# Query and key projections in one PSUM bank, and half of the probabilities' lower halves on VectorE

**Profile.** How to read it: one execution, slowest core, us unless ns; L and a number is a source line. 1 busy time by engine, 2 the same in 40 slices (tenths; PEclk the granted TensorE clock), 3 DMA queues, 4 the chain that set the end, 5 groups by cost and what they waited for, 6 DMA issues and landing times.

```text
span 841.4 us, 13706 instructions
## 1 busy us (share of the span) xinstructions
PE 632.4 (75%) x4488; PEld 368.3 (44%) x4488; DVE 616.1 (73%) x1211; ACT 374.0 (44%) x475; POOL 383.7 (46%) x364
## 2 busy tenths in 40 slices
PE   0540067788887888774399999999999439989997
PEld 0540044455544555453255555555554224444443
DVE  0899878466566665678658787887885689999990
ACT  0662277888888888883211211212112123333331
POOL 6945601767677676872131121111110057666641
PEclk9875579899999989988599999999999859999999
DMA  5833631122121212116220000000000001111111
GB/s 161 345 150 150 234 139 40 43 65 64 55 71 53 65 62 62 53 39 214 87 101 1 0 0 0 0 0 0 1 26 1 0 0 50 52 50 62 50 51 63
DMA packets 35828, 55.94 MB, mean 66 GB/s; under 512 B 6240, under 2 KB 20576, under 8 KB 35280
## 3 DMA queue, kind: packets, MB, share of 16 engines
q1 hardware_dynamic: 31648, 37.19, 13.8%
q0 software_dynamic: 4144, 18.29, 6.2%
HBM read 30.94 MB, written 18.22 MB: 58 GB/s over the span
## 4 chain that ended last, share of the span: by engine, by line
DVE 36%; PE 25%; issue 19%; POOL 14%; ACT 3%; DMA 2%; POOLq 1%; DVEq 0%; SPq 0%; ACTq 0%
PE PS L935 19%; POOL H L516 10%; DVE XG L1678 3%; DVE XG L1679 3%; DVE XG L1281 2%; DVE H L1285 2%; DVE mixed L1714 2%; DVE w_gu L1317 1%; POOL w_down L479 1%; DVE XG L1285 1%; DVE h_blk L1600 1%; DVE H L1296 1%; DVE XG L1290 1%; DVE XG L1288 1%; DMA xt_scratch<-H 1%
## 5 line engine op out<-in xcount | busy, mean ns | idle before, releaser
L935 PE MATMUL PS<-w_gu,mixed 128*128 128x464 f16 (+1 forms) x1152 | 229.8, 359 | 5.7 <-DVE mixed L1582 4.8
L516 POOL TENSOR_TENSOR H<-H 128x1024 f16<-128x1024 f32 x64 | 136.3, 2131 | 64.7 <-ACT H L1113 64.7
L935 PEld LDWEIGHTS PS<-w_gu,mixed 128*128 128x128 f16 x1152 | 112.2, 98 | 115.2 <-issue 8.5
L1369 DVE TENSOR_REDUCE mixed<-PS 128x2 f32<-128x1024 f32 x64 | 78.0, 1218 | 41.5 <-PE PS L754 38.8
L987 PE MATMUL PS<-w_down,qa_all 128*128 128x512 f16 (+1 forms) x352 | 105.3, 381 | 0.0
L576 POOL TENSOR_TENSOR qa_all<-qa_all,a_blk 128x512 f32<-128x512 f32 x16 | 16.9, 1057 | 156.7 <-DVE qa_all L1503 156.7
L1191 ACT ACTIVATE mixed<-PS,sc 128x464 f32<-128x464 f32 (+1 forms) x48 | 30.6, 637 | 105.1 <-PE PS L935 105.1
L1107 ACT ACTIVATE H<-PS 128x1024 f32<-128x1024 f32 x64 | 65.6, 1024 | 13.1 <-PE PS L779 11.2
L798 PEld LDWEIGHTS PS<-mixed,H 128*128 128x128 f16 x1536 | 56.7, 101 | 27.4 <-issue 23.4
L1113 ACT CAST H<-H 128x1024 f16<-128x1024 f32 x64 | 66.6, 1041 | 0.7
L987 PE MATMUL PS<-w_down,mixed 128*128 128x512 f16 (+1 forms) x176 | 66.8, 380 | 0.0
(11 more groups left out here) (185 smaller groups left out, 1231.1 us busy)
## 6 DMA issues: line engine op xcount, KB each, us to landing
H<-XG SPq DMA_DIRECT2D x192, 32.0 KB, 1.9
wt_scratch<-H SPq DMA_DIRECT2D x10, 512.0 KB, 2.7
H<-in_x SPq DMA_DIRECT2D x16, 256.0 KB, 5.2
qa_all<-in_ctx_in SPq DMA_DIRECT2D x16, 256.0 KB, 2.6
x_scratch<-H SPq DMA_DIRECT2D x16, 256.0 KB, 2.0
xt_scratch<-H SPq DMA_DIRECT2D x16, 256.0 KB, 3.2
xg<-x_scratch SPq DMA_DIRECT2D x16, 256.0 KB, 2.7
out_y<-xg SPq DMA_DIRECT2D x16, 256.0 KB, 2.0
```

The lines of the kernel that those rows point to most:

```text
L516: nc.gpsimd.tensor_tensor(p_lo[slot], p32[half], p_hi[slot], ALU.subtract).then_inc(p_lower_ready[half], 1)
L935: last = nc.tensor.matmul(PS[:, 2 * w + slot, 0:w_n], a[u][:, jt * P:(jt + 1) * P], b[:, cc:cc + w_n], start=(k == 0), stop=(k == 3 * NT - 1))
L1369: nc.vector.tensor_reduce(nmx[:, c:c + 2], PS[:, 0:2, :], AX_X, ALU.max, negate=True).then_inc(maxima_ready[half], 1)
```

**Starting point.**

| | us |
|---|---|
| median of 3 runs | 842.73 (842.56 to 843.14) |
| the profiled execution | 843.22 |
| its span in the trace | 841.4 |
| TensorE busy in the span | 632.4 |
| VectorE busy | 616.1 |
| ScalarE busy | 374.0 |
| GpSimd busy | 383.7 |

**Reference program.**

```python
def xattn(Q, K, V, Wq, bq, Wk, bk, Wv, bv, gamma):      # K = V = ctx, Q = layernorm(x)
    q = jnp.einsum('oc,bcn->bon', Wq, Q) + bq[None, :, None]     # (b, 32, 512)
    k = jnp.einsum('oc,bcn->bon', Wk, K) + bk[None, :, None]     # (b, 32, 512)
    v = jnp.einsum('oc,bcn->bon', Wv, V) + bv[None, :, None]     # (b, 64, 512)
    energy = jnp.einsum('bcn,bcm->bnm', q, k)                    # (b, 512, 512)
    attention = jax.nn.softmax(energy, axis=-1)
    return gamma * jnp.einsum('bcm,bnm->bcn', v, attention) + V

x = x + tanh(g_xattn[0]) * xattn(layernorm(x), ctx, ctx, ...)
x = x + tanh(g_ffn[0]) * ffn(layernorm(x), ...)   # quantised weights and activations, silu(gate) * up
```

**Patch.** The key projection goes to partitions 64 to 127 of the bank whose partitions 0 to 63 hold the query projection. One ScalarE and one VectorE instruction of 128 partitions then split both, in place of two of 64 partitions on each; they stand where the key's stood, after the second half's exponential and after the second row maxima. Query and key halves are taken from one buffer by partition, and all of their copies wait for the lower half. The lower half of the second half of a batch's probabilities is made by VectorE, in the next batch's turn, after its first row maxima. The instructions ahead of the loop follow suit.

```diff
@@ -161,7 +161,7 @@
             return H[:, h_at - n:h_at]
 
 
-        qk_hl = [XG[:, (8 + 2 * i) * N:(10 + 2 * i) * N].bitcast(F16) for i in range(2)]
+        qk_hl = [XG[:, (8 + i) * N:(9 + i) * N].bitcast(F16) for i in range(2)]
         p32 = [in_h(2 * N) for _ in range(2)]
         z0 = [in_h(N) for _ in range(2)]
         z = [in_h(N) for _ in range(2)]
...
@@ -392,14 +390,12 @@
 
                 n = 2 * u + b
                 if b == 0:
-                    since(sp, k_projected, ii * 2 + u + 1)
+                    since(sp, qk_lower_ready, ii * 2 + u + 1)
                 else:
                     since(sp, scores_t_ready[1], ii * 4 + n - 3)
-                r = slice(b * QK, (b + 1) * QK)
-                qh, ql, kh, kl = (qk_hl[u][r, i * N:(i + 1) * N] for i in range(4))
+                qh, ql = (qk_hl[u][b * QK:(b + 1) * QK, i * N:(i + 1) * N] for i in range(2))
+                kh, kl = (qk_hl[u][(2 + b) * QK:(3 + b) * QK, i * N:(i + 1) * N] for i in range(2))
                 for dst, parts in ((q_st[n], (qh, qh, ql)), (k_st[n], (kh, kl, kh))):
-                    if b == 0 and dst is k_st[n]:
-                        since(sp, k_lower_ready, ii * 2 + u + 1)
                     for i, part in enumerate(parts):
                         sp.dma_start(dst[i * QK:(i + 1) * QK, :], part).then_inc(qk_stacked[n], 16)
 
@@ -536,8 +532,7 @@
 
             def attention_pass(ii, ahead):
                 for n in range(4):
-                    for half in range(2):
-                        p_lower(ii, n, half)
+                    p_lower(ii, n, 0)
                     i2b, n2 = (ii, n + 2) if n < 2 else (ii + 1, n - 2)
                     if n < 2 or ahead >= 1:
                         split_max(i2b, n2)
@@ -730,14 +725,12 @@
 
             def project_k(ii, u):
                 since(pe, ctx_loaded[u], ii * 16 + 16)
-                since(pe, q_upper_ready, ii * 2 + u + 1)
-                since(pe, q_lower_ready, ii * 2 + u + 1)
-                nc.tensor.matmul(PR[0:2 * QK, :], wk2[:, :], ct[u], start=True, stop=True).then_inc(k_projected, 1)
+                nc.tensor.matmul(PR[2 * QK:4 * QK, :], wk2[:, :], ct[u], start=True, stop=True).then_inc(k_projected, 1)
 
             def project_v(ii, u, bank_of):
                 ik, uk = bank_of
-                since(pe, k_upper_ready, ik * 2 + uk + 1)
-                since(pe, k_lower_ready, ik * 2 + uk + 1)
+                since(pe, qk_upper_ready, ik * 2 + uk + 1)
+                since(pe, qk_lower_ready, ik * 2 + uk + 1)
                 for mt in range(NT):
                     last = nc.tensor.matmul(PR[:, mt * P:(mt + 1) * P], ct[u][:, mt * P:(mt + 1) * P], wv2[:, :],
                                             start=True, stop=True)
...
@@ -1077,15 +1069,10 @@
                 for b in range(2):
                     since(act, qk_stacked[2 * u + b], ii * 96)
 
-            def q_upper(ii, u):
-                since(act, q_projected, ii * 2 + u + 1)
+            def qk_upper(ii, u):
+                since(act, k_projected, ii * 2 + u + 1)
                 halves_free(ii, u)
-                nc.scalar.activation(qk_hl[u][R, 0:N], PR[R, :], ACT.Identity, bias=col[R, 4:5]).then_inc(q_upper_ready, 1)
-
-            def k_upper(ii, u):
-                since(act, k_projected, ii * 2 + u + 1)
-                nc.scalar.activation(qk_hl[u][R, 2 * N:3 * N], PR[R, :], ACT.Identity,
-                                     bias=col[R, 5:6]).then_inc(k_upper_ready, 1)
+                nc.scalar.activation(qk_hl[u][:, 0:N], PR, ACT.Identity, bias=col[:, 4:5]).then_inc(qk_upper_ready, 1)
 
             def v_upper(ii, u):
                 since(act, v_projected, ii * 2 + u + 1)
@@ -1120,8 +1107,6 @@
                     i3, u3, a3 = later(ii, u, 3)
                     i1b, n1 = (ii, n + 1) if n < 3 else (ii + 1, 0)
                     exp(ii, n, 0)
-                    if b == 0 and a2 <= ahead:
-                        q_upper(i2, u2)
                     p_upper(ii, n, 0)
                     if n < 3 or ahead >= 1:
                         rows_out(i1b, n1)
@@ -1132,7 +1117,7 @@
                             residual_start(i1, u1)
                     exp(ii, n, 1)
                     if b == 0 and a2 <= ahead:
-                        k_upper(i2, u2)
+                        qk_upper(i2, u2)
                     if b == 1 and a1 <= ahead:
                         v_upper(i1, u1)
                     p_upper(ii, n, 1)
...
@@ -1344,17 +1327,11 @@
 
 
             PR, RT = PS[:, 6, :], PS[:, 7, :]
-            R = slice(0, 2 * QK)
-
-            def q_lower(ii, u):
-                since(dve, q_upper_ready, ii * 2 + u + 1)
-                stt(qk_hl[u][R, N:2 * N], PR[R, :], col[R, 4:5], qk_hl[u][R, 0:N], ALU.add,
-                    ALU.subtract).then_inc(q_lower_ready, 1)
-
-            def k_lower(ii, u):
-                since(dve, k_upper_ready, ii * 2 + u + 1)
-                stt(qk_hl[u][R, 3 * N:4 * N], PR[R, :], col[R, 5:6], qk_hl[u][R, 2 * N:3 * N], ALU.add,
-                    ALU.subtract).then_inc(k_lower_ready, 1)
+
+            def qk_lower(ii, u):
+                since(dve, qk_upper_ready, ii * 2 + u + 1)
+                stt(qk_hl[u][:, N:2 * N], PR, col[:, 4:5], qk_hl[u][:, 0:N], ALU.add,
+                    ALU.subtract).then_inc(qk_lower_ready, 1)
 
             def v_lower(ii, u):
                 since(dve, v_upper_ready, ii * 2 + u + 1)
@@ -1386,6 +1363,13 @@
                 since(dve, z_ready[u], ii + 1)
                 t = ii * 2 + u
                 stt(X[:, bass.ds(t * N, N)], RT, T1G, z[u], ALU.mult, ALU.add).then_inc(x1_ready[u], 1)
+
+            def p_lower(ii, n, half):
+                g = ii * 4 + n
+                slot = 2 * (n % 2) + half
+                since(dve, p_upper_ready[half], g + 1)
+                since(dve, pv_done[half], g - 1)
+                tt(p_lo[slot], p32[half], p_hi[slot], ALU.subtract).then_inc(p_lower_ready[half], 1)
 
             def stats_x1(ii, u):
                 t = ii * 2 + u
@@ -1408,16 +1392,16 @@
                         since(dve, x1_ready[u_s], i_s + 1)
                     if more2:
                         row_max(i2b, n2, 0)
+                    if not (first and n == 0):
+                        p_lower(*((ii, n - 1) if n else (ii - 1, 3)), 1)
                     if not (first and n < 2):
                         batch_out(m2b, nm2)
-                    if b == 0 and a2 <= ahead:
-                        q_lower(i2, u2)
                     if stats_now:
                         stats_x1(i_s, u_s)
                     if more2:
                         row_max(i2b, n2, 1)
                     if b == 0 and a2 <= ahead:
-                        k_lower(i2, u2)
+                        qk_lower(i2, u2)
                     if b == 1:
                         if a1 <= ahead:
                             v_lower(i1, u1)
...
@@ -1755,7 +1738,7 @@
     cols[:, 2] = np.asarray(g_ffn)[0]
     cols[:, 3] = np.tile(np.asarray(L0_xattn_bv), 2)
     cols[:C, 4] = np.tile(np.asarray(L0_xattn_bq), 2)
-    cols[:C, 5] = np.tile(np.asarray(L0_xattn_bk), 2)
+    cols[C:, 4] = np.tile(np.asarray(L0_xattn_bk), 2)
     mid = np.zeros(IT * P, np.int32)
     mid[:HID] = np.asarray(L0_ffn_ri_mid)
     arrays = {
```

More of the change, by code:

```diff
@@ L259, in flamingo_block @@
         v_projected = sem("v_projected")
[L260 to L263, removed]
+        qk_upper_ready = sem("qk_upper_ready")
+        qk_lower_ready = sem("qk_lower_ready")
         v_upper_ready = sem("v_upper_ready")
@@ L870, in _ @@
             gate_up_weights_back(3, 6)
-            pe.wait_ge(k_upper_ready, 1)
-            pe.wait_ge(k_lower_ready, 1)
+            pe.wait_ge(qk_upper_ready, 1)
+            pe.wait_ge(qk_lower_ready, 1)
             project_q(0, 1)
@@ L1157, in _ @@
             normalise(0, 1)
-            q_upper(0, 0)
             gate_up_weights_upper(0, 3)
-            k_upper(0, 0)
+            qk_upper(0, 0)
             normalise(1, 0)
             gate_up_weights_upper(3, 6)
-            q_upper(0, 1)
             gate_up_weights_upper(6, 9)
-            k_upper(0, 1)
+            qk_upper(0, 1)
             gate_up_weights_upper(9, 12)
@@ L1448, in max_x1 @@
                                         apply_absolute_value=True).then_inc(x1_max_taken, 1)
-            q_lower(0, 0)
             gate_up_weights_lower(0, 3)
-            k_lower(0, 0)
+            qk_lower(0, 0)
             gate_up_weights_lower(3, 6)
-            q_lower(0, 1)
             gate_up_weights_lower(6, 9)
-            k_lower(0, 1)
+            qk_lower(0, 1)
             gate_up_weights_lower(9, 12)
@@ L1467, in _ @@
             passes_ahead(dve, attention_pass)
+            p_lower(PAIRS - 1, 3, 1)
             batch_out(PAIRS - 1, 2)
```

**Forecast.** It took a ring of waits through GpSimd's split to bound attention, with ScalarE setting the pace afterwards. Split wait -20.7, evictions -9.5, new wait +8, last pass +3 gave -19 us: 824 us, 8 times in 10 between 814 and 837.

**Outcome.**

| | before | after |
|---|---|---|
| median, us | 842.64 (842.18 to 843.14, 4 runs) | 816.56 (815.25 to 819.53, 4 runs) |
| the profiled execution, us | 843.22 | 819.53 |
| its span in the trace, us | 841.4 | 817.5 |
| TensorE busy, us | 632.4 | 624.4 |
| VectorE busy | 616.1 | 636.1 |

A forecast was written before the change was run, and what follows sets the result against it.

The forecast's parts named there:

- The main cause: Attention part, about 145 to 365 us: no engine is full; a ring of waits through GpSimd's late split holds all.
- The wait at the split: Attention part: the split comes about 2 us earlier, so ScalarE's wait for TensorE's small product nearly vanishes, up to -20.7 us.
- One upper half of query and key in place of two: Attention part, ScalarE: 14 evictions of 0.68 us come off, -9.5 us.
- A new wait of ScalarE: Batches that project: TensorE's order delays ScalarE's second scores, 0.6 us on each of 14 pairs, +8 us.
- The last pass: Last attention pass: VectorE also normalises, so its idle time does not take in the new lower halves, +3 us.
- VectorE's new instruction: Attention part, VectorE: 32 lower halves of 1024 columns, 1.3 to 1.8 us each, taken in by idle time except last pass.
- The neighbour: VectorE's nearest operation, 1.82 us in a stage where GpSimd also works, used to size the new lower halves.
- The way to the other side: Attention: VectorE's reads collide with GpSimd's, 3 us each, VectorE becomes the ring, near 850 us; slower by over 0.2%: 0.06.
- The sum: Whole kernel: -20.7 - 9.5 + 8 + 3 = -19 us, giving 824 us.

**Why the prediction was mostly right, and where it was not.**

**The main cause.** Before the change, GpSimd made both lower halves of a batch's probabilities, 2.13 us each, and only then split the maxima of the batch after next; TensorE waited for the split with the product that brings the maxima into rows (40.4 us idle ahead of it), and ScalarE waited for that product with its copy (20.7 us). This ring set the length of a pair of batches, 14.8 us, with no engine full. It is the order of GpSimd's instructions and not their amount: the kernel before with nothing changed but the split put between the two halves took 814.9 us (0.9669 of the time before, 0.9648 to 0.969), all of the change's 26 us and a little more, with all the work still on GpSimd; a pair of batches then took 12.7 us. TensorE's higher clock is not behind it: before the change, pairs of the steady passes at full clock took 14.72 to 14.81 us too. The change reaches the same cut by giving the second half to VectorE, so that the split comes right behind the first.

**The wait at the split, predicted at -20.7 us.** Right. In the attention passes ScalarE's wait for that product fell from 21.6 to 2.5 us, 19.1 us less.

**One upper half of query and key in place of two, -9.5 us.** The size was right; adding it up as a gain of its own was not. (The merge is what gives one upper half: query and key in one bank, split together.) ScalarE's busy time over the attention passes fell by 8.9 us (193.57 to 184.65). But the merge has no price of its own: alone it took 844.4 us against 844.2 of the kernel before (1.0004, 0.999 to 1.0019), because what left ScalarE turned into waiting for the ring. On top of the half moved to VectorE it is worth some 10 us: that half alone gave 827.1 us (0.9815), both together 816.6 (0.9695, timed at another time beside the kernel before). On top of the kernel with only the split put between the two halves it is worth 2 us (814.9 to 812.9 us, 0.9669 to 0.9632), and the intervals of the two meet. There ScalarE's busy time in 156 us of steady passes fell from 151.2 to 146.4 us, and its waits rose from 1.1 to 6.3 us: the query's own upper half had filled the time in which ScalarE now waits for TensorE.

**A new wait of ScalarE, +8 us.** The total came out by luck: one part was forecast and too large, the other was not forecast. ScalarE's waits ahead of the exponential grew from 11.2 to 18.9 us, +7.7 us. The prediction put 0.6 us on each of 14 pairs of batches, for TensorE's order of query projection, product, maxima rows and scores. That wait is there: 13 times 0.32 to 0.41 us, 4.8 us in all, and it comes with the merge. In 156 us of steady passes it was absent with only GpSimd's split put between the two halves, and 4.3 us with the merge added to that. The step that failed is that VectorE's lower half would cost ScalarE nothing there. In the whole change the wait for the transposed scores was 12.9 us in those 156 us; with the same order of TensorE, and the second lower half back on GpSimd behind the split, it was 4.3. So, with the merge in place, 8.6 us of 12.9 come with VectorE's lower half: it and the rest of VectorE's turn stand ahead of the second row maximum, the scores' bank comes free later (0.53 us of idling for TensorE at 254.21), and the transposed scores behind it are late (0.64 us for ScalarE).

**The last pass, +3 us.** This step failed: nothing was lost there. From the first exponential of the last pass to the first gate and up product the time went from 68.8 us (from 350.54) to 66.4 us (from 329.14), 2.4 us less, 1.0 of it behind the last transposed scores, although VectorE, which also normalises there, got lower halves to make. What the forecast left out is that VectorE's normalising instructions had been longer beside GpSimd's lower halves: all 16 of these took 12.4 us before and 9.5 us after. Most take 0.55 us, but before the change those at 371.26 and 373.34 took 1.38 and 1.57 us, while GpSimd was making four lower halves nearly without a break from 370 us on; two of each four are now on VectorE. That this is what saved the time was not isolated by a run. Where the last pass begins, something was lost once: TensorE idled 2.17 us for the copies of query and key, and ScalarE 1.72 us behind it; this counts among the waits of the paragraph above.

**VectorE's new instruction, 1.3 to 1.8 us.** Mis-sized: 1.24 us each, 32 times. The neighbour it was taken from was read as a mean of two cases. Its mean of 1.82 us is made of seven instructions of 2.1 us, each begun while GpSimd was in an instruction of its own of 1.93 us, and three of 1.16 to 1.20 us. Where it was not lengthened, the neighbour was as fast as the new instruction. The way to the other side, with 3 us for each and the time near 850 us, needed VectorE to be the one that waits for GpSimd; in the steady passes it was GpSimd that became slower.

**The sum.** Forecast -19 us; the traces hold -23.9 us: -19.1 at the split, -8.9 of ScalarE's work, +7.7 in front of the exponential, -2.2 in small waits and gaps of ScalarE, -1.4 outside the passes. The terms that were off are the last pass (+3 forecast, -2.4 measured from its first exponential on, most of which the terms above contain) and the small ones. The median is 26 us lower because the profiled execution of the kernel after (819.53) was the slowest of four that reach down to 815.25; where the other executions gained their further us was not traced.

**What to carry to other kernels.**

When no engine is full, look for the small instruction that others wait for, and at what its engine does ahead of it: here three instructions of 0.2 us stood behind a second lower half of 2.13 us that nobody waited for. Putting them ahead of it took 29 us off (844.2 to 814.9 us); moving the long one to VectorE, with nothing else changed, took 17 us off (827.1 us).

Price work that is taken off an engine only after asking whether the engine sets the pace, and what filled its time. The same 9 us of ScalarE were worth nothing with the ring in place, some 10 us beside the half moved to VectorE, and 2 us beside the split put between the halves, where ScalarE then waited for TensorE.

Ask as well what a moved instruction stands ahead of on its new engine: here it stood ahead of a row maximum, and 8.6 us of ScalarE's waiting in 156 us came with it. Whether another place in VectorE's order would have cost less was not run.

And look at the single durations behind a mean before taking it for another instruction: 1.82 us stood for instructions of 1.2 and of 2.1 us.

**What the runs showed of the hardware that was not expected.**

Two-input instructions of VectorE and GpSimd slowed each other down, and nearly always it was the later one that took longer. In the kernel after, GpSimd's lower halves took 2.12 to 2.15 us where VectorE's did not overlap, and in steady passes every second one overlapped and took 2.78 to 2.97 us (in the last pass one took 3.19). VectorE's, begun first, kept to 1.21 to 1.25 us but for two of 1.32 and 1.44 us:

```profile
250.54 1.25 DVE L1372 TENSOR_TENSOR H<-H 128x1024 f16<-128x1024 f32 x1
...
250.97 2.81 POOL L512 TENSOR_TENSOR H<-H 128x1024 f16<-128x1024 f32 x1 [0.26 <-ACT H L1100]
```

In the stage that quantises weights, in the kernel before, the order was the other way round, and VectorE's took 2.10 us, where three others took 1.16 to 1.20 us:

```profile
52.71 1.93 POOL L502 TENSOR_TENSOR H<-H,XG 128x1024 f32<-128x1024 f32 x1 [2.22 <-DVE XG L1290]
...
53.62 2.10 DVE L1285 SCALAR_TENSOR_TENSOR H<-H,XG 128x1024 f32<-128x1024 f32 x1
```

The Trainium skill, page "SBUF — State Buffer", section "Who interferes with whom", has it that a VectorE instruction with two inputs in SBUF contends with a GpSimd instruction that reads SBUF, and that whichever comes second waits for the first. These traces agree: 0.68 us were added to GpSimd's where 0.82 us of VectorE's were left, and about 0.9 us to VectorE's where 1.02 us of GpSimd's were left. One pair does not fit by the starts that the trace gives: GpSimd's from 79.18 took 3.91 us, and VectorE's, begun behind it at 80.09, only 1.20. In the steady passes it cost no time, since nobody waited for GpSimd's lower halves. The Trainium skill's page "Perfetto Trace Analysis", section "Optimizing Scalar/DVE Operations", warns that moving work between these two engines might not help, since they share a read port of SBUF. Here the move to VectorE was slower than leaving the half on GpSimd behind the split (0.9695 against 0.9632), but the traces put that down to the row maximum that came later, since VectorE's lower halves kept their length.

VectorE's normalising instructions, too, were longer while GpSimd made lower halves: 0.55 us for most, up to 2.52 us beside GpSimd. All 16 took 12.4 us before, 9.5 us after, and 14.8 us with both halves on GpSimd, the split between them, and the merge.

TensorE's granted clock rose when its waits went. In the stretch of 166 to 322 us it was 0.91 before, between the levels of 1.2 and 2.4 GHz, and 0.91 with the merge alone, where TensorE's small product kept waiting for the split (28.3 and 28.8 us of idling in the stretch). It was 1.00 in the change and in the three other kernels whose split came early, with TensorE busy 124.78 to 138.28 of 156 us. By the Trainium skill's page "TensorE: Matmul & The Clock Gate", Part 1, the throttled level is the default and activity releases it; the trace agrees as far as the two lie together. Its share of the gain is small: before, pairs of batches at full clock took about 14.77 us, and three at a mean clock of 0.88 took 14.77 to 14.83 us. Three longer ones (15.11 to 15.45 us, at 0.82 to 0.89) bring the mean of the ten pairs from 186.80 to 336.21 us to 14.94 us. Even if the clock made all of that, it is 0.17 us a pair, under 3 us in all.
